# A cross-attention layer whose q, k and softmax sums are rearranged by transfers inside SBUF

**Profiler page.** The page is one execution under the profiler, slowest core; times in us unless marked ns, Lnnn a source line. Parts: engine busy times, 40 slices in busy tenths (PEclk is TensorE's granted clock), DMA queues, the critical chain, the costliest instruction groups (busy, mean ns, idle before and its releaser), DMA issues. The chain is left out here.

```text
span 341.6 us, 4945 instructions
## 1 busy us (share of the span) xinstructions
PE 265.8 (78%) x1736; PEld 120.3 (35%) x1736; DVE 194.7 (57%) x475; ACT 156.3 (46%) x228; POOL 111.9 (33%) x129
## 2 busy tenths in 40 slices
PE   5956749665659698979888987989897889694943
PEld 5732423211213143225323432344343234142832
DVE  2880735684376557746874586457637745163153
ACT  1630143423325335753675367455854664744103
POOL 6768100160000404351525072407032421635410
PEclk9996987988869679969998999699989699999895
DMA  7752585065200452267127602921490202321101
GB/s 224 237 182 77 168 112 93 18 143 106 82 4 15 123 79 80 79 139 147 56 79 151 166 27 92 172 70 34 153 169 26 79 23 81 93 77 57 69 0 61
DMA packets 26589, 32.82 MB, mean 96 GB/s; under 512 B 6875, under 2 KB 21187, under 8 KB 26563
## 3 DMA queue, kind: packets, MB, share of 16 engines
q1 hardware_dynamic: 22480, 22.80, 28.6%
q0 software_dynamic: 2160, 7.87, 7.3%
q10 hardware_dynamic: 1923, 1.81, 1.8%
HBM read 18.55 MB, written 9.57 MB: 82 GB/s over the span
## 5 line engine op out<-in xcount | busy, mean ns | idle before, releaser
L808 DVE TENSOR_REDUCE m_neg<-ps 128x3 f32<-128x462 f32 (+1 forms) x200 | 103.4, 563 | 81.4 <-PE ps L1135 80.5
L641 ACT ACTIVATE p_t<-ps 128x1024 f32<-128x1024 f32 x64 | 65.5, 1023 | 70.7 <-PE ps L1162 70.7
L1135 PE MATMUL ps<-k_all,q_st 49*128 49x154 f16 x512 | 37.8, 247 | 25.9 <-DVE m_neg L808 25.0
L1135 PEld LDWEIGHTS ps<-k_all,q_st 49*128 49x128 f16 x512 | 17.5, 98 | 82.9 <-DVE m_neg L808 53.2
L1191 PE MATMUL ps<-p_t,v_all 128*32 128x512 f32 x256 | 42.9, 749 | 0.0
L1196 PE MATMUL ps<-pl_t,v_all 128*128 128x512 f32 x64 | 39.4, 699 | 0.0
L487 POOL TENSOR_TENSOR rs_a<-ve_a,half 128x4 f32<-128x4 f32 x8 | 8.2, 1031 | 94.1 <-DVE ve_a L785 93.9
L1067 PE MATMUL ps<-xn_t,w_t 128*128 128x512 f32 x64 | 32.7, 640 | 5.9 <-issue 5.9
L1162 PE MATMUL ps<-q_st,k_all 50*128 50x512 f16 x128 | 26.9, 416 | 9.9 <-DMA q_st<-m_t 7.8
L521 POOL TENSOR_TENSOR rs_c<-ve_c,half 128x4 f32<-128x4 f32 x8 | 8.2, 1029 | 78.4 <-DVE ve_c L851 78.4
L1215 PE MATMUL ps<-w_t,a_t 128*128 128x256 f32 x128 | 29.7, 385 | 2.4 <-DVE a_t L828 2.4
(11 more groups left out here) (112 smaller groups left out, 313.6 us busy)
## 6 DMA issues: line engine op xcount, KB each, us to landing
q_st<-q_dram SPq DMA_DIRECT2D x42, 128.0 KB, 4.7
x_a<-in_x_dram SPq DMA_DIRECT2D x8, 512.0 KB, 4.3
x_c<-in_x_dram POOLq DMA_DIRECT2D x8, 512.0 KB, 3.9
a_raw<-o_t SPq DMA_DIRECT2D x32, 128.0 KB, 2.7
out_dram<-y POOLq DMA_DIRECT2D x7, 512.0 KB, 3.8
q_dram<-q_hi SPq DMA_DIRECT2D x7, 256.0 KB, 2.2
q_dram<-q_lo SPq DMA_DIRECT2D x7, 256.0 KB, 2.7
k_all<-k_dram SPq DMA_DIRECT2D x6, 120.0 KB, 4.5
```

The costliest lines, as they stand in the source:

```text
L641: nc.scalar.activation(dst, ps[:, SC:SC + 2], ACT.Exp, scale=DK ** -0.5).then_inc(exp_done, 1)
L808: nc.vector.tensor_reduce(m_neg[:, t, at:at + n], ps[:, bank, 0:n * SK].rearrange("p (n k) -> p n k", n=n), X, ALU.max, negate=True).then_ ...
L1135: last = nc.tensor.matmul(dst, q_st[rows, k % QS, p0 + q, t * P:t * P + P], k_all[rows, p0 + q, k // 2, 0:SK], start=True, stop=not own)
```

**Old kernel.**

| what | value |
|---|---|
| median of 3 runs | 344.68 us (341.11 to 346.15) |
| the profiled execution | 343.38 us, span 341.6 us |
| TensorE matmuls busy | 265.8 us, 78% of the span |
| VectorE busy | 194.7 us, 57% |
| ScalarE busy | 156.3 us, 46% |
| GpSimd busy | 111.9 us, 33% |
| data moved by DMA | 32.82 MB in 26589 packets |
| read from and written to HBM | 18.55 MB and 9.57 MB |
| granted TensorE clock, mean | 0.882 of full speed |

**Reference program.**

```python
def attention(Q, K, V, mask, Wq, Wk, Wv, Wo, bo):          # 16 heads of 16
    q, k, v = split(Q @ Wq.T), split(K @ Wk.T), split(V @ Wv.T)
    scores = jnp.einsum('bhsd,bhtd->bhst', q, k) / math.sqrt(16)
    scores = jnp.where(mask, scores, jnp.float32(-1e9))
    attn = jax.nn.softmax(scores, axis=-1)
    out = jnp.einsum('bhst,bhtd->bhsd', attn, v)
    return out.transpose(0, 2, 1, 3).reshape(b, s, d) @ Wo.T + bo

def ffn(x, weight, bias):
    return fp8(x) @ fp8(weight).T + bias

x = x + attention(layernorm(x), ctx, ctx, mask, Wq, Wk, Wv, Wo, bo)   # x (4, 1024, 256), ctx (4, 154, 256)
x = x + ffn(layernorm(x), weight, bias)                               # weight (256, 256)
```

**Change tried.** The four scratch tensors in DRAM go. Each part of q and k is written to its rows of the stacked tile straight from SBUF, one transfer for each copy of it. For a transfer to find its channels in order, the columns of the transposed Wq and Wk are sorted when ScalarE copies them out of PSUM, in four strided instructions for each weight instead of one. The sums go from the heads' tile to the partitions of `sums` in four transfers a block, one for each group of four heads, and the reciprocals' two parts go to `rs_row` in one transfer each. Waits that named a trip's first half now name its landing. Block 0's q is no longer stacked in two halves.

```diff
@@ -130,11 +130,6 @@
     out_rows = out.rearrange("b (s p t) c -> (b s) p t c", p=P, t=T)
     mask_rows = mask.rearrange("a h (s p t) k -> p s t (a h k)", p=P, t=T)
-    q_dram = nc.dram_tensor("q_dram", (2, 2, D, R), F16, kind="Internal").ap()
-    k_dram = nc.dram_tensor("k_dram", (2, D, B * KP), F16, kind="Internal").ap()
-    s_dram = nc.dram_tensor("s_dram", (H * R,), F32, kind="Internal").ap()
-    r_dram = nc.dram_tensor("r_dram", (2, H * R), F16, kind="Internal").ap()
-
     with ExitStack() as stack:
         def sb(name, shape, dt):
             return stack.enter_context(nc.sbuf_tensor(name, shape, dt))
...
@@ -265,8 +260,7 @@
         q_done = sem("q_done")
         qhi_out = sem("qhi_out")
         qlo_out = sem("qlo_out")
-        q_sent = sem("q_sent")
-        q0_stacked = [sem("q0_stacked0"), sem("q0_stacked1")]
+        q0_stacked = sem("q0_stacked")
         q_stacked = [sem("q_stacked0"), sem("q_stacked1")]
         max_done = sem("max_done")
...
@@ -311,18 +303,9 @@
         def q_is_stacked(engine, k):
             if k == 0:
-                engine.wait_ge(q0_stacked[0], 96)
-                engine.wait_ge(q0_stacked[1], 96)
+                engine.wait_ge(q0_stacked, 96)
             else:
                 engine.wait_ge(q_stacked[k % 2], 96 * ((k + 1) // 2))
-
-        def stack_q0(engine, half, s):
-
-            for n, part in enumerate((0, 0, 1)):
-                row = 64 * s + DK * n
-                engine.dma_start(q_st[row:row + DK, 0, 4 * half:4 * half + 4],
-                                 q_dram[0, part].rearrange("(p s d) r -> s d p r", s=2, d=DK)[
-                                     s][:, 4 * half:4 * half + 4]).then_inc(q0_stacked[half], 16)
         block = stack.enter_context(nc.Block())
...
@@ -333,22 +316,15 @@
                     sp.wait_ge(xn_ready, k - XS + 1)
                 sp.dma_start(x_a[:, k % XS], x_rows[k]).then_inc(x_a_in[k % XS], 16)
-            def send_q(k):
-                sp.wait_ge(qhi_out, C * (k + 1))
-                sp.wait_ge(qlo_out, C * (k + 1))
-                for n, part in enumerate((q_hi, q_lo)):
-                    sp.dma_start(q_dram[k % 2, n].rearrange("(c p) r -> p c r", p=P), part[:]).then_inc(q_sent, 16)
-
             def stack_q(k):
-                sp.wait_ge(q_sent, 32 * (k + 1))
                 if k >= QS:
                     sp.wait_ge(sc_done, NZ * (k - QS + 1))
-                for s in range(2):
-                    for n, part in enumerate((0, 0, 1)):
-                        row = 64 * s + DK * n
-                        sp.dma_start(q_st[row:row + DK, k % QS],
-                                     q_dram[k % 2, part].rearrange("(p s d) r -> s d p r", s=2, d=DK)[s]
-                                     ).then_inc(q_stacked[k % 2], 16)
+                for ready, part, rows in ((qhi_out, q_hi, (0, 1)), (qlo_out, q_lo, (2,))):
+                    for s in range(2):
+                        sp.wait_ge(ready, C * k + s + 1)
+                        for n in rows:
+                            row = 64 * s + DK * n
+                            sp.dma_start(q_st[row:row + DK, k % QS], part[:, s]).then_inc(q_stacked[k % 2], 16)
             def stack_m_half(half):
                 sp.wait_ge(mt_out, half + 1)
...
@@ -370,25 +346,18 @@
                 sp.dma_start(a_raw[64 * (g % 2):64 * (g % 2) + 64, k % 2, g // 2], o_t[0:P:2, k % 2, g]
                              ).then_inc(a_in[k % 2], 16)
-            def sums_and_last_outputs(k):
-                sp.wait_ge(ot_out, G * k + G)
-                sp.dma_start(s_dram.rearrange("(g i r) -> i g r", i=4, r=R), o_t[1:P:32, k % 2]
-                             ).then_inc(sums_sent, 16)
-                outputs(k, G - 1)
-                sp.wait_ge(sums_sent, 16 * (k + 1))
-                if k >= 1:
+            def sums_out(k, g):
+                sp.wait_ge(ot_out, G * k + g + 1)
+                if g == 0 and k >= 1:
                     sp.wait_ge(recip, k)
-                sp.dma_start(sums[:, :], s_dram.rearrange("(p w) -> p w", p=P)).then_inc(sums_in, 16)
-
-            def send_reciprocals(k):
-                sp.wait_ge(rs_split, 2 * (k + 1))
-                sp.dma_start(r_dram.rearrange("i (p w) -> p i w", p=P), rs_16[:]).then_inc(rs_sent, 16)
-
-            def load_reciprocals(k):
-                sp.wait_ge(rs_sent, 16 * (k + 1))
+                sp.dma_start(sums[32 * g:32 * g + 32, :], o_t[1:P:32, k % 2, g]).then_inc(sums_in, 16)
+
+            def reciprocals_out(k):
                 if k >= 1:
                     sp.wait_ge(rs_spread, C * k)
-                sp.dma_start(rs_row[:, :], r_dram.rearrange("i (h r) -> (i h) r", r=R)).then_inc(rsrow_in, 16)
+                for i in range(2):
+                    sp.wait_ge(rs_split, 2 * k + i + 1)
+                    sp.dma_start(rs_row[H * i:H * i + H, :], rs_16[:, i]).then_inc(rsrow_in, 16)
             load_x_a(0)
             sp.dma_start(mask_in[:, :, :].rearrange("p (s t) k -> p s t k", s=ST), mask_rows).then_inc(mask_in_s, 16)
...
@@ -409,26 +378,20 @@
                 sp.dma_start(k_all[row:row + 1].rearrange("r p b k -> r (p b) k"),
                              bass.AP(neg_row[:].tensor, 0, [[KP, 1], [0, NP * B], [1, KP]])).then_inc(k_built[0], 16)
             sp.wait_ge(khi_out, 2 * C)
-            sp.wait_ge(klo_out, 2 * C)
-            for n, part in enumerate((k_hi, k_lo)):
-                sp.dma_start(k_dram[n].rearrange("(c p) k -> p c k", p=P),
-                             part[:].rearrange("p c b k -> p c (b k)")).then_inc(k_sent, 16)
-            sp.wait_ge(k_sent, 32)
             def stack_keys(lo, hi, built):
-                for s in range(2):
-                    for n, part in enumerate((0, 1, 0)):
-                        row = 64 * s + DK * n
-                        sp.dma_start(k_all[row:row + DK, :, lo:hi],
-                                     k_dram[part].rearrange("(p s d) (b k) -> s d p b k", s=2, d=DK, k=KP)[
-                                         s][:, :, lo:hi]).then_inc(built, 16)
+                for ready, part, rows in ((khi_out, k_hi, (0, 2)), (klo_out, k_lo, (1,))):
+                    sp.wait_ge(ready, 2 * C)
+                    for s in range(2):
+                        for n in rows:
+                            row = 64 * s + DK * n
+                            sp.dma_start(k_all[row:row + DK, :, lo:hi], part[:, s, lo:hi]).then_inc(built, 16)
             stack_keys(0, 1, k_built[0])
-            sp.wait_ge(q_sent, 32)
             sp.wait_ge(q_ones, 1)
-            stack_q0(sp, 0, 0)
-            stack_q0(sp, 1, 0)
-            send_q(1)
+            for s in range(2):
+                sp.wait_ge(qlo_out, s + 1)
+                sp.dma_start(q_st[64 * s + 2 * DK:64 * s + 3 * DK, 0], q_lo[:, s]).then_inc(q0_stacked, 16)
             sp.wait_ge(q_ones, 2)
             stack_q(1)
             stack_m_half(0)
...
@@ -439,30 +402,30 @@
                 if l < NB:
                     load_x_a(l)
                 if j >= 0:
-                    sums_and_last_outputs(j)
+                    sums_out(j, 3)
+                    outputs(j, 3)
+                sums_out(k, 0)
                 outputs(k, 0)
                 if k == 0:
                     stack_m_half(1)
                 if j >= 0:
-                    send_reciprocals(j)
-                if a < NB:
-                    send_q(a)
-                outputs(k, 1)
-                if j >= 0:
-                    load_reciprocals(j)
+                    reciprocals_out(j)
                 if a < NB:
                     if a == 2:
                         sp.wait_ge(q_ones, 3)
                     stack_q(a)
+                sums_out(k, 1)
+                outputs(k, 1)
+                sums_out(k, 2)
                 outputs(k, 2)
                 if n < NB:
                     stack_m(n)
             for k in range(NB):
                 step(k)
-            sums_and_last_outputs(LAST)
-            send_reciprocals(LAST)
-            load_reciprocals(LAST)
+            sums_out(LAST, 3)
+            outputs(LAST, 3)
+            reciprocals_out(LAST)
             for u in range(C):
                 sp.wait_ge(y_last, u + 1)
                 sp.dma_start(out_rows[LAST, :, 2 * u:2 * u + 2], y[:, 1, 2 * u:2 * u + 2]).then_inc(last_stored, 16)
...
@@ -593,6 +556,16 @@
             def weight_out(n, i, bank):
                 evacuate(n, w_t[:, i].rearrange("p c n -> p (c n)"), ps[:, bank])
+            def sorted_weight_out(n, i, bank):
+
+                act.wait_ge(pro_pe, n)
+                for s in range(2):
+                    for c in range(C):
+                        last = nc.scalar.activation(
+                            w_t[:, i, c, s * P:(s + 1) * P].rearrange("q (d p) -> q p d", d=DK),
+                            ps[:, bank, c * D:(c + 1) * D].rearrange("q (p s d) -> q s p d", s=2, d=DK)[:, s], ACT.Copy)
+                last.then_inc(pro_act, 1)
+
             def key_high(n):
```

(40 more changed lines are left out.)

**Effect.** The kernel now needs 1.8% more time.

The changed kernel took 348.64 us (346.30 to 351.75, four runs) against 342.89 us (340.99 to 346.15) for the kernel before, a ratio of 1.0179 with a 95% interval of 1.01 to 1.0258. Measured once more, in ten runs beside thirteen, it took 348.00 us against 343.78, and the ratio was 1.0165, interval 1.0123 to 1.0206. Ratios and intervals leave out slow executions (more than 1.5% above the fastest of the same kernel), while a time in us is the median of all. So the changed kernel is slower by about 1.7%, some 5.7 us; the forecast was 344.5.

The account below looks back on a forecast made before the run. TensorE (78% busy) was taken to set the pace; prologue costs of about +1.2 to +2.4 us, less 0 to 2, less 0.3, summed to close to zero, giving 344.5 us, between 340.5 and 348.5.

Parts of the forecast that it names:

- The weight copies: In the prologue, ScalarE's four q transfers ahead of the last two weight copies cost 0.8 to 2 us, sorting 0.4.
- The gap at the branch: In the prologue, quieter queues may shorten TensorE's 5.85 us gap before 28.55, at the branch, by 0 to 2 us.
- The steps gain nothing: In the eight steps TensorE sets the pace and earlier landings are not used, so they gain about nothing.
- The transfer ahead of the maxima: At step ends, a transfer ahead of the maxima: 0.5 us in seven steps; with prologue's 1 to 2 us, 349.5 us.
- The end: At the end sums arrive some 2 us sooner, but TensorE's warm-up matmuls end last, at 323.7, so no gain.

**Why the prediction was wrong.**

The forecast of 344.5 us stood for no change, and the kernel became slower by 1.7%. Undone part by part, the change has two losses of like size and one gain. Moving block 0's q and the keys inside SBUF costs 1.4 to 1.5%, about 5 us: with that part alone put back through DRAM the ratio to the kernel before went from 1.0165 to 1.0011, and, where the sums were through DRAM already, from 1.0031 to 0.9893. Moving the sums and reciprocals inside SBUF costs 1.2 to 1.3%, some 4 to 4.6 us: put back through DRAM, they took the ratio from 1.0165 to 1.0031, and, with q and the keys put back already, from 1.0011 to 0.9893. What is left, the later blocks' q and the sorted weights, gains 1.1% (0.9893, interval 0.9819 to 0.9966). By an estimate from the intervals of these ratios, each loss is known to within 0.6 to 0.9%. The gain nearly cancels the second loss, so the outcome is about the size of the first: the start, where TensorE resumes late behind its branch, at 31.66 instead of 28.55 us.

- **The weight copies: right.** The prediction had ScalarE's four q transfers delay the last weight copies, and with them TensorE's branch, by 0.8 to 2 us, and the sorting add 0.4. The copy ended 1.88 us later, at 24.92 instead of 23.04; about 0.5 of it is the sorting, by which ScalarE's first copy of q came at 18.77 instead of 18.23. With the transfers issued behind the copies the copy ended at 22.17, TensorE resumed at 28.68 instead of 31.66 us, and the ratio was 1.008.
- **The gap at the branch: this step failed.** The prediction said that quieter queues would shorten TensorE's gap by up to 2 us, and so cancelled the term above. The queues were fuller: from the end of the copy to the first matmul it took 6.74 us instead of 5.51. The six q transfers are issued from 21.1 us on, where the reads back from DRAM began at 24.3 and the last three came behind the gap, at 32.3; so all of q moves in the gap or just ahead of it, with the DMA engines' share of time above 1 for 94 to 129 GB/s from 24 to 28 us. With one eighth of that traffic and the copy as late, TensorE resumed 4.27 us behind the copy, and with q and the keys through DRAM again 4.17 us. The bytes taken away, the writes to DRAM, were not the ones in the way: before the change they were over at 24.3 us, when the reads began. The 1.2 us longer gap and the 1.9 us later copy make up the late start of 3.1 us.
- **The steps gain nothing: right in sum, by luck.** The prediction read from slack (no idle time before the reciprocal, 11 us for q) that the eight steps would stay. From the first to the last transposing of maxima, which comes once a step, they took 238.1 us before and 237.6 and 238.7 in two executions of the changed kernel, and the waits stayed but for 0.7 us in step 0. Yet two parts lie under this sum that the prediction put at nothing: the sums' part costs 1.2 to 1.3%, and the later q gains 1.1%. The waits did not show it: after the same wait of 2.16 us in step 1 TensorE ran at a granted clock of 0.50 (1.2 GHz) in the changed kernel and 1.00 (2.4 GHz) with sums and start through DRAM, and step 1 took 41.98 and 37.84 us.
- **The transfer ahead of the maxima: partly right.** The named way to a slower kernel was 0.5 us a step by a transfer put ahead of the maxima, with 1 to 2 us of the prologue, and 349.5 us in all. The wait came only in step 0, 0.68 us (1.21 to 1.89). With that one order turned round the wait fell to 1.15 and the step from 23.69 to 21.11 us, but the ratio was 1.0154, so it is not what makes the kernel slower. That 349.5 lies near the measured 348.64 is luck.
- **The end: right.** The wait for the last sums fell from 4.86 to 2.41 us and brought nothing, as TensorE's warm-up ended last, at 326.6 us.

Open: of the 5 us that the start's part costs the traces place 3.1 at the branch, or 3.7 against the changed kernel with that part put back (27.92 us); the rest is not located, and q and the keys were not put back one by one. Open too is why the clock takes the slower course with the sums inside SBUF. The kernel before, with its sums through DRAM, also had a step 1 of 41.32 us, so their path alone does not settle the course; the size of the part is measured, its link to the clock is only read from the traces.

**What to carry to other kernels.**

Ask of an earlier transfer what it now runs beside: block 0's q, sent sooner and in full, ran beside TensorE's branch, probably the fetch of its code, and took time in a queue of ScalarE's that the branch waited for. Place transfers behind what the next branch needs, and issue the one that is needed soonest first on its queue. Where the same work runs at two granted clocks, undo a large change part by part: a part that loses and a part that gains can both hide behind one ratio.

**What was not expected of the hardware.**

- Straight transfers from SBUF to SBUF took a DMA share of 1.05 to 1.19 for 94 to 129 GB/s, where before the share was 0.46 and 0.55 for 103 and 141 GB/s. Less data moved did not mean freer queues here.
- With the reciprocals' reading and one output issued behind the next q's six transfers, and no byte more, the kernel took 372.86 us; ahead of them, 344.50 us. TensorE waited 3.13 us for the reading in one step.
- A part of the clock's course repeats: step 1 took 37.85 and 37.84 us in two kernels with the sums through DRAM and different starts, and 41.98 and 42.32 us in two executions of the changed one.
